# First layers of a decoder kernel: quarter-array matmuls, norms and squares on ScalarE, block scores on 128 partitions, and a new order

## The chip, the core and the metric

One core of a Trainium2 chip runs the whole program. The metric is device time in microseconds, the median of three runs. Engines: TensorE (PE), VectorE (DVE), ScalarE (ACT), GpSimd (POOL) and SyncE (SP), with 16 DMA engines behind the queues.

## What is computed

The input is `x` of 8 batches x 256 tokens x 256 features, with a context of the same shape. Five layers with different bodies come first, each `x = x + layer(layernorm(x))`; then a sixth layer, itself 6 rounds of local attention and feed-forward.

```python
x = x + _L0_attn_ref(_layernorm(x), Wq, Wk, Wv, Wo)            # a: attention over features, 16 heads
x = x + _L0_xattn_ref(_layernorm(x), ctx, ctx, gates, out_w)   # b: mLSTM cell, per-head norm at its end
x = x + _L0_ffn_ref(_layernorm(x), ...)                        # c: product-key experts + gated MLP
x = x + _L1_attn_ref(_layernorm(x), Wk, Wq, Wv)                # d: causal attention, one head
x = x + _L1_xattn_ref(_layernorm(x), ctx, mask, ...)           # e: pooled queries (blocks of 16 tokens)
x = x + _L1_ffn_ref(_layernorm(x), ...)                        # late layers: 6 x (local attention + FF)

# inside c
down = down_embed[indices]; up = up_embed[indices]             # 4 heads x 8 experts per token
w = jnp.einsum('btd,bthkd->bthk', hidden_states, down)
w = silu(w) * softmax(scores)
experts_states = jnp.einsum('bthk,bthkd->btd', w, up)
mlp = silu(h @ Wg.T) * (h @ Wu.T) @ Wd.T
return mlp + experts_states
```

## The kernel before

The kernel has two stages with a barrier of all engines between them: `first_layers` (layers a to e) and the late layers. The change touches only `first_layers`.

**Pieces and order.** `first_layers` cuts the work of one batch element `n` into named pieces: `a_q` is layer a's query projection, `c_up3` the fourth share of the experts' up-projection. For each engine a hand-written table `ORDER[engine]` lists the pieces of one step with an offset: `("c_up10", -5)` in step `s` works on batch element `s-5`. So five or six batch elements are in flight, one layer apart, and each engine runs its list strictly in that order. Nothing is scheduled at run time: an instruction that waits for a semaphore holds up everything behind it on its engine.

**The expert loop (layer c).** Each token needs 32 rows of the expert table, each 512 numbers wide (256 of `down`, 256 of `up`). They come in 16 "halves" (`HALVES`) of 4 (`HALF`) indirect DMAs, 128 rows each, so 64 gathers per batch element. For half `j`:

- POOL, `c_gather{j}` (L382): 4 indirect DMAs into buffer `j % 4` of `rows` (`RH = 4`), after `rows_used` says that half `j-4` was consumed;
- DVE, `c_dot{j}` (L1057): 4 dot products of the tokens with the `down` part;
- ACT, `c_tanh{j}` (L796), then DVE, `c_coef{j}` (L1069, L1070): the weight of each expert;
- ACT, `c_diag{j}` (L804): 4 diagonal 128x128 matrices, identity times weight;
- PE, `c_up{j}` (L601): 4 matmuls `diag x up rows`, 128x128 by 256 columns, added up in the PSUM bank `facc`.

The MLP's down-projection `c_y0`, `c_y1` (L590) adds into the same bank. When all is in, DVE `c_add` (L1089) adds `facc` to `x` and sets `c_added`, for which the next batch element's first matmul into `facc` waits. All other PE results go through a ring of 7 PSUM banks (`BANKS`, shown as `fp`).

**Norms.** DVE measures mean and variance (L881 to L886), POOL raises the variance to -1/2 (L369), DVE applies `(x - mean) * rstd` (L895, two instructions). The per-head norm in layer b squares and sums on DVE (L981, L982).

**Layer e.** The 16 pooled queries use 16 partitions: `e_w0`, `e_w1` (L671) multiply `pooled` (128x16) by 512 columns, `e_q` (L681) turns them, `e_s` (L692) makes scores on 64 partitions, softmax runs on 64 partitions x 1024 numbers (L1133 to L1144, L829), and `e_y` (L721) multiplies 16 columns of weights at a time.

**The late layers** load their weights over buffers of the first stage and work on 48 blocks (8 batch elements x 6 rounds). They already use quarter-array matmuls in one place, `scores` (L1622): 16 matmuls of 64 rows x 64 columns, over two PSUM banks.

## Time and profile before

| | us |
|---|---|
| median of 3 runs (4043.51 to 4049.5) | 4043.77 |
| profiled execution, device time | 4053.16 |
| its span, first to last instruction | 4051.4 |
| first gather of batch element 0 (start) | 106.73 |
| last gather of batch element 7 (start) | 1030.88 |
| first vector instruction of the late layers (start) | 1092.47 |

The profiled execution took 4053.16 us, 9.4 us above the median; its span is 1.8 us shorter than its own time. A record of PE is one pass; an f32 matmul shows as two records, so "x8" in a PE row is four matmuls. A PE row's duration contains the drain of the last matmul; what a piece costs the engine is the distance from its start to the start of the next row. PEclk is the granted TensorE clock as a share of full speed.

### The profile page before, as it was taken

How to read it: one execution, taken by the hardware profiler on the slowest of the kernel's cores; microseconds unless marked ns; L12 is line 12 of the kernel's file. 1: busy time of each engine (PE TensorE's matmuls, PEld its weight loads, DVE VectorE, ACT ScalarE, POOL GpSimd, SP SyncE). 2: the span in 40 equal slices, each digit the busy share in tenths (PEclk: the TensorE clock that was granted, in tenths of full speed). 3: DMA queues.
4: the chain of work that ended last, by engine and by line, in shares of the span. 5: the costliest groups of instructions: out<-in, count | busy, mean ns of one | idle time of the engine just before them, and what ended most of it. 6: DMA issues, size and time to landing. Idle time of an engine off the chain costs nothing.

```text
span 4051.4 us, 75813 instructions
## 1 busy us (share of the span) xinstructions
PE 3818.7 (94%) x25720; PEld 2768.4 (68%) x25720; DVE 2826.8 (70%) x9152; ACT 2277.3 (56%) x6594; POOL 2245.4 (55%) x2091
## 2 busy tenths in 40 slices
PE   7699999887679999999999999999999999999998
PEld 5577777665346777777777777777777777777766
DVE  4577787676367777777777777777777777777763
ACT  2333434343256667666666666666766666666663
POOL 1556565566266655555565565565555556556540
PEclk8899999999889999999999999999999999999999
DMA  3655555556200001000100001000010000000000
GB/s 118 153 152 143 150 153 145 144 160 197 62 1 6 7 4 39 18 25 7 39 14 29 6 6 37 17 29 4 7 39 14 29 6 26 17 31 13 5 7 27
DMA packets 110542, 210.95 MB, mean 52 GB/s; under 512 B 22320, under 2 KB 71504, under 8 KB 108624
## 3 DMA queue, kind: packets, MB, share of 16 engines
q0 software_dynamic: 40960, 134.25, 12.4%
q1 hardware_dynamic: 69056, 71.71, 5.5%
q8 instruction: 210, 3.44, 0.3%
q14 instruction: 172, 1.41, 0.1%
q10 hardware_dynamic: 144, 0.13, 0.0%
HBM read 191.39 MB, written 2.10 MB: 48 GB/s over the span
## 4 chain that ended last, share of the span: by engine, by line
PE 67%; issue 2%; DVE 2%; POOL 1%; ACT 1%; DMA 0%; SPq 0%; DVEq 0%; POOLq 0%; ACTq 0%
PE pj L1594 23%; PE pj L1674 12%; PE y_ps L1657 8%; PE y_ps L1683 6%; PE sc L1622 5%; PE o_ps L1648 4%; PE tp L1633 4%; PE tp L1602 4%; PE tp L1572 1%; POOL l_qk_rot L1535 1%; ACT l_probs L1753 0%; DVE l_probs L1890 0%; DVE l_qk_cos L1866 0%; POOL l_r_q L1540 0%; DMA l_xf<-l_stream 0%
## 5 line engine op out<-in xcount | busy, mean ns | idle before, releaser
L1594 PE MATMUL pj<-w_qkv,l_xT 128*128 128x512 f32 x2304 | 1063.4, 598 | 6.9 <-DMA l_qk_gain<-in_gains 3.2
L1535 POOL TENSOR_TENSOR l_qk_rot<-l_qk_cos,l_qk_sin 128x512 f32<-128x512 f32 x384 | 565.4, 1472 | 840.2 <-DVE l_qk_sin L1869 555.3
L382 POOL DMA_INDIRECT f_rows<-in_emb,f_expert x512 | 516.6, 1009 | 390.8 <-PE facc L601 189.4
L1594 PEld LDWEIGHTS pj<-w_qkv,l_xT 128*128 128x128 f32 x2304 | 413.8, 191 | 385.5 <-issue 375.8
L1753 ACT ACTIVATE l_probs<-l_probs,l_low 128x128 f32<-128x128 f32 x1536 | 594.0, 391 | 2.5 <-DVE l_low L1890 0.7
L1674 PE MATMUL pj<-l_xnT,l_w 128*128 128x256 f32 x2112 | 511.0, 387 | 2.2 <-issue 1.2
L1861 DVE TENSOR_REDUCE l_ss<-l_qk_sq 128x8 f32<-128x512 f32 x384 | 261.6, 681 | 325.0 <-ACT l_qk_sq L1740 173.0
L1890 DVE CUSTOM_DVE_ANT_0 l_probs<-sc,l_shut,l_r_q 128x128 f32<-128x128 f32 x1536 | 440.2, 344 | 54.5 <-PE tp L1633 46.6
L1718 ACT ACTIVATE l_qk_raw<-pj 128x512 f32<-128x512 f32 x384 | 227.3, 592 | 434.2 <-PE pj L1594 419.3
L1674 PEld LDWEIGHTS pj<-l_xnT,l_w 128*128 128x128 f32 x2112 | 383.9, 190 | 65.0 <-issue 17.4
L1657 PE MATMUL y_ps<-w_o,l_oT 128*128 128x256 f32 x1536 | 341.2, 380 | 3.5 <-ACT l_oT L1718 3.5
L1657 PEld LDWEIGHTS y_ps<-w_o,l_oT 128*128 128x128 f32 x1536 | 292.8, 191 | 63.9 <-issue 22.0
L1540 POOL TENSOR_TENSOR l_r_q<-l_ssm,l_minus_half 128x8 f32<-128x8 f32 x192 | 320.6, 1670 | 16.0
L1540 POOL TENSOR_TENSOR l_r_k<-l_ssm,l_minus_half 128x8 f32<-128x8 f32 x192 | 320.6, 1670 | 16.0
L1866 DVE TENSOR_TENSOR l_qk_cos<-l_qk_raw,l_rope 128x512 f32<-128x512 f32 x384 | 302.2, 787 | 0.0
L601 PE MATMUL facc<-f_rows,f_diag 128*128 128x256 f32 x1024 | 269.4, 413 | 33.0 <-ACT f_diag L804 25.9
L1921 DVE TENSOR_SCALAR l_hT<-pj,l_ff_cols 128x256 f32<-128x256 f32 (+1 forms) x282 | 135.2, 480 | 231.5 <-ACT l_gate L1781 231.5
L1753 ACT ACTIVATION_READ_ACCUMULATOR l_probs<-l_probs,l_low 128x1 f32 x1536 | 291.9, 190 | 0.0
L1683 PE MATMUL y_ps<-l_w,l_hT 128*128 128x256 f32 x1128 | 266.3, 386 | 0.7 <-DVE l_hT L1928 0.7
L1633 PEld LDWEIGHTS tp<-identity,l_probs 128*128 128x128 f32 x1536 | 180.8, 141 | 119.3 <-issue 97.0
L601 PEld LDWEIGHTS facc<-f_rows,f_diag 128*128 128x128 f32 x1024 | 206.7, 208 | 80.1 <-issue 38.0
L1633 PE MATMUL tp<-identity,l_probs 128*128 128x128 f32 x1536 | 239.6, 279 | 14.7 <-DVE l_probs L1900 5.7
(324 smaller groups left out, 7171.5 us busy)
## 6 DMA issues: line engine op xcount, KB each, us to landing
w_qkv<-in_L_ffn_Wqkv SPq DMA_DIRECT2D x12, 1024.0 KB
l_w<-in_ff_w SPq DMA_DIRECT2D x6, 1408.0 KB, 6.1
f_rows<-in_emb,f_expert POOLq DMA_INDIRECT x512
w_o<-in_L_ffn_Wo SPq DMA_DIRECT2D x6, 1024.0 KB
w_qkv<-in_L_ffn_Wqkv SPq DMA_DIRECT2D x12, 512.0 KB
l_xf<-l_stream SPq DMA_DIRECT2D x48, 128.0 KB
l_xf<-l_stream SPq DMA_DIRECT2D x48, 127.0 KB
l_w<-in_ff_w SPq DMA_DIRECT2D x6, 768.0 KB, 4.8
```

Of the source, the lines that this page charges most:

```text
L382: pool.indirect_dma_start(rows[:, j % RH, k, :], None, dram["emb"], bass.IndirectOffsetOnAxis(ap=expert[:, n % 2, at:at + 1], axis=0)).the ...
L601: last = pe.matmul(acc[:, j // (HALVES // TILES), :], diag[:, j % 2, k, :], rows[:, j % RH, k, D:2 * D], start=(first and k == 0), stop=(f ...
L1535: pool.tensor_tensor(qk_rot[:, i % ROTS, :], qk_cos[:, b, :], qk_sin[:, b, :], ALU.add).then_inc(rotated if s == 0 else pool_front, 1)
L1540: pool.tensor_tensor(inv_norm, ssm[:, b, :], minus_half[:, :], ALU.pow).then_inc(pool_front, 1)
L1594: last = pe.matmul(pj[b][:, :], xT[:, k, t * P:(t + 1) * P], w_qkv[:, k, s * INNER + c * 512:s * INNER + (c + 1) * 512], start=(k == 0), s ...
L1633: last = pe.transpose(bank[:, at:at + P], probs[:, u % 2, 2 * p + x, t * P:(t + 1) * P], ident[:, :])
L1657: last = pe.matmul(y_ps[:, t, :], oT[:, k, t * P:(t + 1) * P], w_o[:, k, :], start=(t == 0 and k == 0), stop=(t == TILES - 1 and k == HP - 1))
L1674: last = pe.matmul(pj[b][:, s * SEQ:(s + 1) * SEQ], w_1[:, k, at:at + P], xnT[:, k, :], start=(k == 0), stop=(k == KC - 1))
L1683: last = pe.matmul(y_ps[:, t, :], hT[:, f, t * P:(t + 1) * P], w_2[:, f, :], start=(f == 0), stop=(f == FC - 1))
L1753: last = nc.scalar.activation(tile, tile, ACT.Exp, bias=low[:, u % 2, at, t:t + 1], scale=-1.0, accum_out=p_sum[:, u % 2, at, t:t + 1])
L1866: nc.vector.tensor_tensor(cos, raw, table(0, 0, DH), ALU.mult)
L1890: last = nc.vector.tensor_tensor_reduce(probs[:, u % 2, at, t * P:(t + 1) * P], sc[x][:, cols], shut[:, t, :], r_q[:, par, t, h:h + 1], 3. ...
```

## The change

- **Quarter tiles for the experts.** `c_diag` makes 128x64 instead of 128x128 matrices, `pairs` (two 64x64 identities above each other) times the weight. `c_up` issues, for each pair of rows `k`, `k+1`, four matmuls of 64 rows x 64 columns instead of two of 128x128. Row half `i` adds into its own bank `acc[i]`; `c_y` splits its output columns the same way. The result then lies in two banks, where the matmuls with `s = 1` have swapped the token halves.
- **A fold.** ACT `c_fold` copies both banks into `folding` once all of `c_y` and `c_up` are done; PE `c_fold` adds them with two 512-column matmuls against `pairs`; DVE `c_add` adds the result to `x`. The second accumulator takes one bank, so `BANKS` is 6.
- **Norms.** DVE makes `shift = -mean * rstd` (one small instruction), ACT applies `Identity(scale=rstd, bias=shift)`, two instructions per norm. The copies `a_k` and `d_k` move from DVE to ACT. The squares of layer b become eight `Square` activations with a sum each.
- **Layer e on 128 partitions.** `e_w` and `e_y` use four column tiles of 32, scores and softmax run on 128 partitions x 512 numbers.
- **Constants.** POOL makes `pairs`, zeroes two strips and copies `unpool` to three more quadrants before its first piece.
- **Order.** All five tables are new.

```diff
-    BANKS = 7
+    BANKS = 6
...
-        diag = sb("diag", [P, 2, HALF, P])
+        diag = sb("diag", [P, 2, HALF, HP])
...
-                    for k in range(HALF):
-                        last = pe.matmul(acc[:, j // (HALVES // TILES), :], diag[:, j % 2, k, :], rows[:, j % RH, k, D:2 * D],
-                                         start=(first and k == 0), stop=(final and k == HALF - 1))
+                    for k in range(0, HALF, 2):
+                        for s in range(2):
+                            for i in range(2):
+                                rows_at, out_at = slice(i * HP, (i + 1) * HP), slice((i ^ s) * HP, (i ^ s) * HP + HP)
+                                last = pe.matmul(acc[i][out_at, j // (HALVES // TILES), :], diag[rows_at, j % 2, k + s, :], rows[rows_at, j % RH, k + s, D:2 * D],
+                                                 start=((first_up if s else first) and k == 0), stop=(final and k == HALF - 2), skip_group_check=True)
                     last.then_inc(rows_used, 1)
...
+            def c_fold(n):
+                pe.wait_ge(c_copied, n + 1)
+                s = Slot("c_fold", n)
+                wait(pe, s.taken, s.before)
+                for i in range(2):
+                    last = pe.matmul(s.bank[i * HP:(i + 1) * HP, :], pairs[:, :], folding[:, i, :, :].rearrange("p t d -> p (t d)"), start=True, stop=True)
...
-                    for k in range(KC):
-                        last = pe.matmul(s.bank[0:NB, :], pooled[:, k, :], e_wq[:, k, i * 512:(i + 1) * 512], start=(k == 0), stop=(k == KC - 1))
+                for k in range(KC):
+                    for g in range(4):
+                        last = pe.matmul(s.bank[g * QUAD:(g + 1) * QUAD, 0:SEQ], both[:, k * NB:k * NB + QUAD], e_wq[:, k, g * 256:(g + 1) * 256],
+                                         start=(k == 0), stop=(k == KC - 1), skip_group_check=True)
...
+            def c_fold(n):
+                act.wait_ge(m_used[0], n + 1)
+                act.wait_ge(m_used[1], n + 1)
+                act.wait_ge(rows_used, HALVES * (n + 1))
+                wait(act, ps_full, Slot("e_pT", n - 1).full if n > 0 else 0)
+                for i in range(2):
+                    last = F(folding[:, i, :, :], acc[i][:, :, :], ACT.Copy)
+                last.then_inc(c_copied, 1)
...
+                    for t in range(TILES):
+                        last = F(norm_out(s, n)[:, t, :], xall[:, n, t, :], ACT.Identity, scale=rstd[:, t:t + 1], bias=shift[s][:, t:t + 1])
...
+                for th in range(TILES * H4):
+                    last = F(b_sq[:, th, :], b_u[:, th, :], ACT.Square, accum_out=b_mean[:, th:th + 1])
```

One line of PE's table in the middle of a step, of before and of the change:

```diff
-        ("c_up5", -4), ("b_h0", -3), ("e_w0", -5), ("b_h1", -3), ("e_w1", -5), ("c_up6", -4), ("e_q", -5), ("a_hT", -1), ("b_cT", -2), ("e_s0", -5),
+        ("c_up5", -4), ("e_q", -5), ("e_s0", -5), ("e_s1", -5), ("c_y1", -4), ("c_up6", -4), ("e_pT", -5), ("e_cT", -4), ("e_o", -5), ("c_up7", -4),
```

What that does on PE, in the middle of a step, where layer e's queries (L671, after: L710) and scores (L692, after: L730) stand among the experts' `c_up` (L601, after: L629). Before:

```order
L671 MATMUL fp<-f_e_wq,f_pooled 16x512 x2
L601 MATMUL facc<-f_rows,f_diag 128x256 x4
L681 MATMUL fp<-identity,f_e_p 128x16 x8
L410 MATMUL fp<-identity,f_h_ad 128x128 x4
L410 MATMUL fp<-identity,f_ctx_b 128x128 x4
L692 MATMUL fp<-f_e_kT,f_e_qT 64x256 x4
L601 MATMUL facc<-f_rows,f_diag 128x256 x8
```

And in the changed kernel:

```order
L710 MATMUL fp<-f_e_wq,f_pooled 32x256 x8
L629 MATMUL facc<-f_rows,f_diag 64x256 x8
L719 MATMUL fp<-identity,f_e_p 128x128 x2
L730 MATMUL fp<-f_e_kT,f_e_qT 64x256 x4
L614 MATMUL facc<-w_qkv,f_mT 64x256 x16
L629 MATMUL facc<-f_rows,f_diag 64x256 x8
L740 MATMUL fp<-identity,f_e_p 128x128 x4
```

One `c_up` is now eight matmuls of 64 rows and columns instead of four whole ones, the turns of the next batch elements are gone from between query and score, and `c_y1` stands there.

The end of the accumulation on PE, where the last `c_up` of a batch element meets the MLP (L578, after: L601) and the first `c_y` of the next (L590, after: L614). Before:

```order
L601 MATMUL facc<-f_rows,f_diag 128x256 x4
L578 MATMUL fp<-f_hT_c,w_qkv 128x256 x4
L601 MATMUL facc<-f_rows,f_diag 128x256 x8
L578 MATMUL fp<-f_hT_c,w_qkv 128x256 x4
L590 MATMUL facc<-w_qkv,f_mT 128x256 x8
L601 MATMUL facc<-f_rows,f_diag 128x256 x4
```

And in the changed kernel:

```order
L629 MATMUL facc<-f_rows,f_diag 64x256 x8
L601 MATMUL fp<-f_hT_c,w_qkv 128x256 x8
L629 MATMUL facc<-f_rows,f_diag 64x256 x8
L601 MATMUL fp<-f_hT_c,w_qkv 128x256 x4
L639 MATMUL fp<-f_e_p,f_pairs 64x512 x2
L614 MATMUL facc<-w_qkv,f_mT 64x256 x16
L629 MATMUL facc<-f_rows,f_diag 64x256 x8
```

The fold (L639) stands between the last MLP piece and the next `c_y0`.

The same place on ACT, where the last diagonals of a batch element (L804, after: L845) are made. Before:

```order
L804 ACTIVATE f_diag<-identity,f_coef 128x128 x4
L791 ACTIVATE f_sm_e<-f_sm_d 128x64
L768 ACTIVATE f_g_f<-f_g_raw 4x256
L769 ACTIVATE f_g_e<-f_g_raw 4x256
L771 ACTIVATE f_g_e<-f_g_e 4x256
L772 ACT_TABLE_LOAD
```

And in the changed kernel:

```order
L832 ACTIVATE f_sm_e<-f_sm_d 128x64
L845 ACTIVATE f_diag<-f_pairs,f_coef 128x64 x4
L855 ACTIVATE f_e_p<-facc 128x512 x2
L837 ACTIVATE f_tanhs<-f_dots 128x4
L845 ACTIVATE f_diag<-f_pairs,f_coef 128x64 x4
L864 ACTIVATE f_mT<-fp 128x256 x4
L884 ACTIVATE f_h_ad<-x_all,f_shift_d,f_rstd_d 128x256 x2
```

ACT's copy of the two banks (L855, into a buffer shared with layer e) now stands directly behind the last diagonals, and the next batch element's tanh, diagonals and MLP halves are queued behind it.

## Rows read from the trace of the kernel before

**Rows 1.** The page: busy time, share of the span and instructions of each engine.

```profile
PE 3818.7 (94%) x25720; PEld 2768.4 (68%) x25720; DVE 2826.8 (70%) x9152; ACT 2277.3 (56%) x6594; POOL 2245.4 (55%) x2091
```

**Rows 2.** Stretches: start:end and length, busy us (instructions) by engine, PEclk, DMA, GB/s.

```profile
core 0: us, PE busy (x) PEld busy (x) DVE busy (x) ACT busy (x) POOL busy (x), PEclk, DMA share, GB/s
222.00:930.00 708.00, 647.52 (x3206) 502.99 (x3205) 525.74 (x2157) 273.37 (x826) 422.83 (x423) 0.95 0.56 149
930.00:1031.00 101.00, 75.65 (x332) 56.87 (x330) 52.15 (x225) 33.74 (x113) 64.25 (x66) 0.90 0.74 207
1041.00:1092.00 51.00, 31.30 (x127) 18.18 (x127) 15.26 (x35) 7.80 (x22) 1.39 (x2) 0.80 0.00 0
1293.00:4051.00 2758.00, 2733.81 (x20218) 1957.94 (x20215) 1969.79 (x5827) 1793.99 (x5144) 1536.33 (x1370) 1.00 0.06 18
```

**Rows 3.** Timeline of POOL, gathers: start, us, line, op, tiles, [idle before <-releaser].

```profile
106.73 1.22 POOL L382 DMA_INDIRECT f_rows<-in_emb,f_expert  x1 [24.89 <-DVE f_expert L1043]
...
221.54 1.10 POOL L382 DMA_INDIRECT f_rows<-in_emb,f_expert  x1 [2.61 <-PE facc L601]
...
481.15 0.95 POOL L382 DMA_INDIRECT f_rows<-in_emb,f_expert  x1 [0.30 <-issue]
482.41 0.95 POOL L382 DMA_INDIRECT f_rows<-in_emb,f_expert  x1 [0.31 <-issue]
...
929.71 1.02 POOL L382 DMA_INDIRECT f_rows<-in_emb,f_expert  x1 [0.19 <-issue]
...
1030.88 1.11 POOL L382 DMA_INDIRECT f_rows<-in_emb,f_expert  x1 [0.30 <-issue]
```

**Rows 4.** Waits in 222 to 930 us: engine, tile, line <- releaser: total us, times, longest.

```profile
POOL f_rows L382 <- PE facc L601: 156.3, 47, 7.6
...
POOL f_rows L382 <- remote: 20.9, 9, 2.6
```

**Rows 5.** Timeline of PE in a step at full clock (630 to 705 us).

```profile
632.06 1.89 PE L601 MATMUL facc<-f_rows,f_diag 128*128 128x256 f32 x8
633.79 1.00 PE L535 MATMUL fp<-f_ctx_one,f_b_c 128*128 128x65 f32 x8
634.72 1.89 PE L671 MATMUL fp<-f_e_wq,f_pooled 128*16 128x512 f32 x4
636.54 0.44 PE L544 MATMUL fp<-f_ctx_one,f_b_c 128*128 128x65 f32 x2
...
661.26 3.63 PE L721 MATMUL fp<-f_e_wo,f_e_o 128*16 128x256 f32 x16
664.82 0.66 PE L410 MATMUL fp<-identity,f_h_be 128*128 128x128 f32 x4
```

**Rows 6.** Timeline of PE in the late layers, around the quarter-array matmuls L1622.

```profile
1500.63 1.89 PE L1674 MATMUL pj<-l_xnT,l_w 128*128 128x256 f32 x8
1502.45 1.10 PE L1622 MATMUL sc<-l_kT,l_qT 64*64 64x128 f32 x32
1503.49 0.66 PE L1633 MATMUL tp<-identity,l_probs 128*128 128x128 f32 x4
```

**Rows 7.** Groups in 222 to 930 us: busy us, mean ns of one | idle before.

```profile
L895 DVE TENSOR_SCALAR f_h_be<-x_all,f_mv_e,f_rstd_e 128x256 f32<-128x256 f32 x12 | 4.5, 417 | 1.3 <-issue 1.3
...
L1137 DVE TENSOR_TENSOR f_e_p<-f_e_p,f_shut 64x1024 f32<-64x1024 f32 x6 | 7.3, 1218 | 0.2
...
L982 DVE TENSOR_REDUCE f_b_mean<-f_pair_buf 128x8 f32<-128x512 f32 x6 | 4.1, 686 | 0.2
```

**Rows 8.** The same groups, of ACT: diagonals and layer e's exponentials.

```profile
L804 ACT ACTIVATE f_diag<-identity,f_coef 128x128 f32<-128x128 f32 x380 | 120.9, 390 | 78.4 <-DVE f_coef L1070 39.9 <-issue 20.9 <-PE facc L601 17.5
...
L829 ACT ACTIVATE f_e_p<-f_e_p,f_e_neg 64x256 f32<-64x256 f32 x24 | 11.9, 497 | 3.1 <-DVE f_e_neg L1139 3.1
```

**Rows 9.** Timelines of DVE and PE from the last accumulation to the barrier.

```profile
1040.97 0.69 DVE L1089 TENSOR_TENSOR x_all<-facc,x_all 128x512 f32<-128x512 f32 x1 [3.56 <-PE facc L601]
...
1064.46 5.11 PE L671 MATMUL fp<-f_e_wq,f_pooled 128*16 128x512 f32 x8 [0.83 <-issue]
...
1083.99 5.60 PE L721 MATMUL fp<-f_e_wo,f_e_o 128*16 128x256 f32 x16 [0.37 <-ACT f_e_o L757]
...
1092.47 0.96 DVE L1823 TENSOR_SCALAR l_stream<-x_all,entry_mv,entry_rstd 128x256 f32<-128x256 f32 x1 [0.55 <-PEq L116]
```

**Rows 10.** Timeline of POOL at the start: the last constants, then its first piece.

```profile
8.10 0.85 POOL L332 TENSOR_SCALAR_AFFINE_SELECT f_unpool<-f_unpool 16x256 f32<-16x256 f32 x2
...
9.58 0.72 POOL L369 TENSOR_TENSOR f_rstd_a<-f_var_eps_a,f_minus_half 128x2 f32<-128x2 f32 x1 [0.18 <-POOL f_g_raw L337]
```

More of the change, by code:

```diff
@@ L251, in last_before @@
             earlier = [c for event, c in PS_COUNT.items() if event[0] in readers.split() and c < PS_COUNT[name, n]]
+            earlier += [PS_COUNT[reader, n - 1] for reader in readers.split() if n > 0 and reader[0] == name[0]]
             return max(earlier) + 1 if earlier else 0
@@ L589, in down @@
                         for i in chunks:
-                            last = pe.matmul(acc[:, t, :], mT[:, i, t * P:(t + 1) * P], c_wd[:, i, :], start=(first and t == 0 and i == chunks[0]),
-                                             stop=(final and t == TILES - 1 and i == chunks[-1]))
+                            for j in range(2):
+                                last = pe.matmul(acc[j][j * HP:(j + 1) * HP, t, :], mT[:, i, t * P + j * HP:t * P + (j + 1) * HP], c_wd[:, i, :],
+                                                 start=(first and t == 0 and i == chunks[0]), stop=(final and t == TILES - 1 and i == chunks[-1]), skip_group_check=True)
                     last.then_inc(m_used[half], 1)
@@ L691, in scores @@
                     for half in range(2):
-                        last = pe.matmul(s.bank[0:4 * NB, half * SEQ:(half + 1) * SEQ], e_qT[r, half, :], e_kT[r, half, :], start=True, stop=True)
+                        last = pe.matmul(s.bank[half * DH:(half + 1) * DH, 0:SEQ], e_qT[r, half, :], e_kT[r, half, :], start=True, stop=True)
                     last.then_inc(ps_full, 1)
@@ L719, in e_y_ @@
                 wait(pe, s.taken, s.before)
-                for c in range(8):
-                    last = pe.matmul(s.bank[0:NB, 0:D], e_o[:, c * NB:(c + 1) * NB], e_wo[:, c, :], start=(c == 0), stop=(c == 7))
+                for h in range(2):
+                    for g in range(4):
+                        c = 2 * g + h
+                        last = pe.matmul(s.bank[g * QUAD:(g + 1) * QUAD, 0:D], e_o[:, c * NB:c * NB + QUAD], e_wo[:, c, :], start=(h == 0), stop=(h == 1), skip_group_check=True)
                 last.then_inc(ps_full, 1)
@@ L1125, in each @@
             def each(x, k):
[L1126 removed]
+                return x[:, :].rearrange("p (a n) -> p a n", a=1).broadcast_to([P, k, SEQ])
             def e_s(n):
```

215 lines of the change are left out of this document (127 added, 88 removed), and 31 rows, old and new, of the table ORDER.

## The prediction

> **What bounds the kernel now.** The page first: PE is busy 94% of the span [rows 1]. That is a mean over two stages, so the stretches come next. From 1293 to 4051 us, the late layers, PE is busy 2733.8 of 2758 us at full clock; in 222 to 930 us it is busy 647.5 of 708 at a clock of 0.95, DVE 525.7, ACT 273.4, POOL 422.8 [rows 2]. The change touches only the stage that ends at 1092.47 us [rows 9]; the late layers behind the barrier keep their code, and I take their 2959 us as fixed.
>
> In the first stage the gathers are one unbroken sequence of 8 rounds of 64: round 0 starts at 106.73 us, round 1 at 221.54, round 7 at 929.71, the last gather at 1030.88 [rows 3]. So the stage is 106.7 us of filling, 114.8 for round 0, six rounds of (929.71 - 221.54) / 6 = 118.0, 101.2 for round 7, and 61.6 of draining. What sets 118.0? POOL, if nothing stops it, issues a gather each 1.26 us (481.15 to 482.41 [rows 3]): 80 us for 64. In the six rounds it waits 156.3 us for PE's `c_up` and 20.9 for a releaser that the profile can't name [rows 4]. Without the wait for PE a round would be (708.2 - 156.3) / 6 = 92.0 us: POOL's floor. PE is busy 647.5 / 6 = 107.9 us of each 118 (drains included), DVE 87.6, ACT 45.6 [rows 2]. The DMA engines are loaded 0.56, and 0.74 in round 7, where they move 207 GB/s instead of 149: they are no bound [rows 2]. So PE's in-order stream holds the gather ring, with 26 us per round between today's time and the next floor.
>
> **The change, part by part, per round, at full clock.**
>
> *`c_up`.* One costs 1.73 us now (632.06 to 633.79 [rows 5]), four matmuls of 256 columns at 0.43; a round has 16, 27.7 us. After, it is eight matmuls on four quarter tiles. If four run side by side at the pace of one, it costs 2 x 0.43 = 0.87. The nearest row is the late layers' L1622: 16 quarter matmuls of 128 columns in 1.04 us (1502.45 to 1503.49 [rows 6]), 0.26 per four, where a whole matmul of 128 columns would take 0.43 / 2 = 0.22. That is 1.2 times ideal, at a size where starting an instruction weighs twice as much as at 256 columns. Bounds 0.87 and 1.05; I take 0.90, since twice the columns should hide the start. 16 x (1.73 - 0.90) = 13.3 us less (10.9 to 13.8). It differs from L1622 in one thing: it adds to what the bank holds; that case is a rival below.
>
> *`e_w` and `e_y`.* `e_w` costs 2 x 1.82 us (634.72 to 636.54 is one of its two parts), `e_y` 3.56 (661.26 to 664.82) [rows 5]. Each becomes eight matmuls of 256 columns, four column tiles side by side: 0.87, say 0.9. That is 2.7 less each. Scores, turns and probabilities of layer e change by some tenths each way; taken as nothing.
>
> *`c_y`* streams as many columns as before, two tiles at a time: no change. *The fold* adds two matmuls of 512 columns on two column tiles: 0.9 more.
>
> *Going in and out of tiles.* The four matmuls ahead of L1622 take 1.82 us (1500.63 to 1502.45 [rows 6]) where four of the same size take 1.73 [rows 5]: 0.09 for the way in. About 20 times per round (16 `c_up`, `c_y`, fold, `e_w`, `e_y`) that is 1.8 us; 0 if it hides, 3.6 if the way out costs as much. The Trainium skill says (TensorEngine Tiling (Array Packing), Key Properties) that changing the tiling mode drains the array. That speaks against scattering `c_up` singly among whole matmuls, as this order does; the trace agrees as far as the 0.09 us in front of L1622 goes. Without a drain the sum below would be 17.8 instead of 16.0 us.
>
> *Sum on PE:* 13.3 + 2.7 + 2.7 - 0.9 - 1.8 = 16.0 us. The clock is 0.95 [rows 2], so the work takes about 5% longer than at full clock: 16.8, taken as 17. PE then needs some 91 of the busy 107.9.
>
> *DVE* gives away five norms of two instructions of 0.417 us, three copies, the square and the sum of layer b (0.686 each), and half of each of layer e's passes (1.218 for 1024 numbers) [rows 7]: about 10 of its 87.6 us. It isn't the bound: worth nothing of itself, but its waits shrink. *ACT* takes ten norm instructions at some 0.5, two copies, eight squares with their sums and two fold copies, about 10 us, and gives back 64 diagonals half as wide (0.497 us for 256 columns and 0.390 for 128 make 0.05 for 64) and half the exponentials [rows 8], about 5. At 51 of 100 us it isn't full, but its queue is longer in front of each tanh and diagonal. *POOL* issues the same gathers.
>
> *Waits added.* ACT's fold waits for the last `c_up`; queued behind it are the next batch element's tanh, diagonals and an MLP half, for which the next `c_up` waits. PE's next `c_y0` waits for two copies of about 0.6 us instead of one DVE add of 0.69 [rows 9] that stood in the same place, behind one MLP piece of 1.73 us that covers most of it. Each norm gains a hop POOL to DVE to ACT, some 0.5 us, covered in the steady rounds by other batch elements. One bank less shortens PE's lead. I leave these at nothing in the forecast and in the second rival.
>
> **Sum over the stage.** Six rounds at 118.0 - 17 = 101, still above POOL's 92: 102 us. Round 0 has fewer pieces between: 12. Round 7 is at 101.2, with POOL waiting little: 7. The fill grows: POOL's constants end at 9.58 us and the first norm waits for them [rows 10]; memsets, two selects (two of 256 columns take 0.85) and three copies add about 3 us, hops and squares 2 more: -5. The drain from 1040.97 to 1092.47 is one batch element alone [rows 9]: `e_w` 5.11 to 1.7 and `e_y` 5.60 to 1.8 (at half clock), layer e's three long DVE passes 0.5 less each, two exponentials 1.0, against the fold and hops of 3: 9 less with the last two `c_up`. Total 102 + 12 + 7 - 5 + 9 = 125 us. The profiled span would be 4051.4 - 125 = 3926; from the median, 4043.8 - 125 = **3919 us**, taking it that the profiled run's 9.4 us above the median are the same in both.
>
> **Rivals.**
> *POOL's floor is reached.* The order is new on all engines and DVE is relieved; if `c_up` is never late, rounds are 92: six times 26, round 0 20, round 7 12, fill and drain as above: 192 us less, 3852. For it: PE would need 91 busy us of 92, drains included, and 26 us of waiting is all PE's. Against: a PE that must be busy all the time and still answer at once.
> *Half comes back.* For: ACT waits 39.9 us for coefficients and 17.5 for PE in six rounds [rows 8], so part of a round is the chain gather, dot, tanh, coefficient, diagonal, `c_up`, which small tiles hardly shorten; ACT's queue is longer, a bank is gone, and a PE with gaps is granted less clock (0.90 at 75.7 busy of 101 us, 0.95 at 91% [rows 2]). Then a round loses 8.5 us: 51 + 6 + 4 - 5 + 9 = 65, 3979.
> *Slower: quarter tiles that add up don't overlap.* L1622 starts a fresh sum each time; here four tiles read and write two banks of running sums. If they run one by one, `c_up` costs 8 x 0.43 = 3.46 us, 27.7 more per round, `e_w` and `e_y` stay as they are, fold and switching add 2.7: 30 x 8 = 243, 4287 us. It turns the sign where a `c_up` costs 1.73 + 2.7 / 16 = 1.90 us, with `e_w` and `e_y` unchanged. Against it: a whole matmul also adds in its bank, at the same 0.43.
> *No change:* the new order loses what tiles win. For it nothing but the number of moved pieces.
>
> **Chances.** Forecast (3880 to 3945) 0.52; POOL's floor (3840 to 3880) 0.19; half back (3945 to 4000) 0.21; no change 0.02; slower 0.06. The range leaves out the outer ends of the two middle rivals and the last two cases: 3850 to 3985. A change of 0.2%, 8 us, is about what a measurement of this kernel can tell from none: faster 0.92, same 0.02, slower 0.06.
>
> **What would show it.** In the changed kernel's trace: `c_up` start to next start at 0.87 to 1.05 us (over 1.7: the third rival); gathers of one round 101 us apart (92: the first; 108 or more: the second); POOL's wait for PE down from 26 to about 9 us per round; first gather at about 112 us; late layers 2959 us from barrier to end; the drain 42 us. The forecast fails if the late layers move, if the fill grows by more than 10 us, or if another engine takes PE's place.

## The result and the profile after

The changed kernel takes **4015.4 us** (median of 9 runs, 4007.5 to 4025.1) against 4049.9 us of the kernel before beside it (10 runs, 4043.5 to 4053.9): a ratio of 0.992, 95% interval 0.991 to 0.993. The forecast was 3919 us in a range of 3850 to 3985. The direction is right; of 125 forecast microseconds 33 to 35 came. The two profiled executions lie further apart, 43.4 us (spans of 4051.4 and 4008.0): the one before took 3 us more than its kernel's median of 4049.9, the one after 6 us less than 4015.4. The tables and rounds below are read from these two.

First the page of the changed kernel, as in [rows 1], then the stretches as in [rows 2]: six rounds, the last round, the drain, the late layers.

```profile
PE 3741.9 (93%) x27016; PEld 2644.0 (66%) x27016; DVE 2758.2 (69%) x9072; ACT 2305.6 (58%) x6802; POOL 2238.5 (56%) x2099
```

```profile
216.50:894.50 678.00, 585.10 (x4187) 406.07 (x4186) 478.23 (x2106) 290.46 (x980) 415.90 (x422) 0.90 0.60 157
894.50:991.50 97.00, 65.38 (x485) 40.05 (x485) 46.82 (x215) 30.92 (x112) 63.44 (x65) 0.83 0.82 209
1006.00:1051.00 45.00, 25.97 (x127) 18.09 (x125) 10.61 (x31) 9.36 (x23) 1.39 (x2) 0.69 0.00 0
1237.00:4007.00 2770.00, 2746.87 (x20326) 1967.36 (x20324) 1981.21 (x5858) 1804.83 (x5180) 1544.59 (x1377) 1.00 0.06 18
```

PE lost busy time, as forecast in kind: it is busy 97.5 us of each of the six rounds where it was busy 107.9; the forecast had 91. But the round shrank by 5.0 us only, and the granted clock fell from 0.95 to 0.90. The starts of the rounds, read from the gathers as in [rows 3]:

| part of the first stage, us | before | after | forecast change | change |
|---|---|---|---|---|
| first gather | 106.7 | 113.7 | +5 | +7.0 |
| round 0 | 114.8 | 102.7 | -12 | -12.1 |
| six rounds | 6 x 118.0 | 6 x 113.0 | -102 | -30.1 |
| round 7 | 101.2 | 97.0 | -7 | -4.1 |
| last gather to late layers | 61.6 | 59.6 | -9 | -2.0 |
| late layers | 2958.9 | 2956.9 | 0 | -2.0 |

One term carries the miss: the six steady rounds. What PE does there is told by its timeline, a step of the changed kernel (the columns of [rows 5]):

```profile
602.51 1.07 PE L710 MATMUL fp<-f_e_wq,f_pooled 128*32 128x256 f32 x16
603.52 1.09 PE L629 MATMUL facc<-f_rows,f_diag 64*64 64x256 f32 x16
605.38 0.44 PE L719 MATMUL fp<-identity,f_e_p 128*128 128x128 f32 x2 [0.77 <-issue]
608.30 1.23 PE L730 MATMUL fp<-f_e_kT,f_e_qT 64*64 64x256 f32 x8 [2.48 <-ACT f_e_qT L904]
609.46 4.83 PE L614 MATMUL facc<-w_qkv,f_mT 128*64 128x256 f32 x32
614.22 1.09 PE L629 MATMUL facc<-f_rows,f_diag 64*64 64x256 f32 x16
615.24 0.66 PE L740 MATMUL fp<-identity,f_e_p 128*128 128x128 f32 x4
...
617.63 1.09 PE L629 MATMUL facc<-f_rows,f_diag 64*64 64x256 f32 x16
619.60 1.09 PE L629 MATMUL facc<-f_rows,f_diag 64*64 64x256 f32 x16 [0.88 <-ACT f_diag L845]
623.58 1.12 PE L433 MATMUL fp<-identity,f_hc 128*128 128x128 f32 x4 [2.89 <-issue]
624.63 1.93 PE L761 MATMUL fp<-f_e_wo,f_e_o 128*32 128x256 f32 x16
628.80 2.08 PE L769 MATMUL fp<-f_e_y,f_unpool 128*128 128x256 f32 x4 [2.24 <-ACT f_e_y L798]
...
642.04 1.89 PE L451 MATMUL fp<-f_ctxT_e,f_e_wk 128*128 128x256 f32 x8
643.77 1.89 PE L442 MATMUL fp<-w_o,f_hT_ad 128*128 128x256 f32 x8
645.59 1.09 PE L629 MATMUL facc<-f_rows,f_diag 64*64 64x256 f32 x16
```

A single `c_up` (L629) takes 1.02 us from start to next start (614.22 to 615.24): four quarter tiles that add into running sums do work side by side. Where two stand in a row, both together take 1.89:

```profile
545.72 1.96 PE L629 MATMUL facc<-f_rows,f_diag 64*64 64x256 f32 x32
547.61 0.62 PE L516 MATMUL fp<-f_hT_b,f_gate_w 128*36 128x256 f32 x2
```

So the second one adds 0.87, twice the 0.43 of a whole-array matmul of 256 columns, and what is left of the 1.02, some 0.16 us, is paid once for the way into and out of the tiles.

`e_w` (L710) takes 1.01 us for both parts. But from 602 to 631 us PE stands still ahead of five of the rows shown, and what follows a gap is often slow: `c_y` (L614) takes 4.8 us here, with a granted clock of 0.50 between 609.5 and 611 us. Its eight whole-array matmuls took 3.6 ([rows 5] has `e_y`, with as many of the same size), and in the new form it takes 3.55 wherever the clock is full, so the forecast "no change" holds for it. `e_y` (L761) takes 1.9, at a clock of 0.50.

The waits of POOL and PE in 216.5 to 894.5 us, as in [rows 4]:

```profile
POOL f_rows L405 <- PE facc L629: 104.0, 40, 6.4
POOL f_rows L405 <- issue: 103.1, 328, 2.1
POOL f_rows L405 <- remote: 30.0, 16, 2.6
POOL f_rstd_e L392 <- DVE f_var_eps_e L963: 13.4, 4, 4.4
...
PE fp L433 <- ACT f_hc L884: 14.4, 5, 4.5
PE fp L451 <- issue: 11.0, 4, 4.3
PE facc L629 <- issue: 8.1, 13, 1.2
PE facc L629 <- ACT f_diag L845: 7.7, 6, 2.7
PE fp L719 <- ACT f_e_p L798: 6.7, 3, 2.3
PE fp L730 <- ACT f_e_qT L904: 6.4, 6, 2.5
PE fp L639 <- ACT f_e_p L855: 6.0, 1, 6.0
```

POOL still waits 17 us a round for `c_up` (26 before, 9 forecast), although PE is idle for longer than before. PE's new waits are spread over ScalarE's results: layer c's normalization (`f_hc`), diagonals, layer e's copies. PE's busy time went from 647.5 to 585.1 us in the six rounds (10.4 less per round) and the rest from 60.5 to 92.9 (5.4 more per round): the 5.0 us of the table. The time at the half clock rose from 72 to 139 us; 67 us more at half speed are up to 34 us of busy time, 5.6 a round, that a full clock would not have needed.

### The profile page after: what moved, and what is told of

It reads as the page before. It is cut to its first block, busy times and chain, and to the rows that moved or that the text cites. A ratio compares the mean times of both kernels' runs of the same rounds, so it can differ in the third digit from the quotient of the medians.

```text
span 4008.0 us, 78634 instructions
## 1 busy us (share of the span) xinstructions
PE 3741.9 (93%) x27016; PEld 2644.0 (66%) x27016; DVE 2758.2 (69%) x9072; ACT 2305.6 (58%) x6802; POOL 2238.5 (56%) x2099
## 4 chain that ended last, share of the span: by engine, by line
PE 68%; issue 2%; DVE 2%; POOL 1%; ACT 1%; DMA 0%; SPq 0%; DVEq 0%; POOLq 0%; ACTq 0%
PE pj L1657 23%; PE pj L1737 12%; PE y_ps L1720 8%; PE y_ps L1746 6%; PE sc L1685 5%; PE o_ps L1711 4%; PE tp L1696 4%; PE tp L1665 4%; PE tp L1635 1%; POOL l_qk_rot L1598 1%; ACT l_probs L1816 0%; DVE l_probs L1953 0%; POOL l_r_q L1603 0%; DVE l_qk_cos L1929 0%; DMA l_xf<-l_stream 0%
## 5 line engine op out<-in xcount | busy, mean ns | idle before, releaser
L405 POOL DMA_INDIRECT f_rows<-in_emb,f_expert x512 | 505.6, 988 | 334.8 <-issue 136.4
L1608 POOL TENSOR_TENSOR l_qk_rot<-l_qk_rot,l_r_k 128x512 f32<-128x512 f32 x192 | 242.3, 1262 | 15.0
L1665 PEld LDWEIGHTS tp<-identity,l_qk_rot 128*128 128x128 f32 x1536 | 188.6, 143 | 88.9 <-issue 68.0
```

The lines of the kernel that those rows point to most:

```text
L405: pool.indirect_dma_start(rows[:, j % RH, k, :], None, dram["emb"], bass.IndirectOffsetOnAxis(ap=expert[:, n % 2, at:at + 1], axis=0)).the ...
L1665: last = pe.transpose(bank[:, m * P:(m + 1) * P], qk_rot[:, i % ROTS, m * P:(m + 1) * P], ident[:, :])
```

## The experiments

Each time is a median; ratios are to runs of the kernel before on the same chip, with 95% intervals. A ratio difference of 0.001 is 4.0 us. The theories at the start: (1) the work that moved to ScalarE makes PE wait; (2) the gaps cost clock; (3) the new order or the missing bank; (4) the gathers.

### Small tiles alone, and everything but the small tiles

The kernel before with this part alone (its fold stands in front of `c_y0`, with layer c's addition from the fold's bank):

```diff
-    BANKS = 7
+    BANKS = 6
-        ("c_m7", -4), ("c_y0", -4), ("c_up0", -4), ...
+        ("c_m7", -4), ("c_fold", -5), ("c_y0", -4), ("c_up0", -4), ...
-        diag = sb("diag", [P, 2, HALF, P])
+        diag = sb("diag", [P, 2, HALF, HP])
```

> The order, the normalizations, the squares, the block scores of the kernel before, with one part of the change alone: quarter tiles for c_up, the two-half c_y, the fold and its copy, and one bank less. Theory 1 (the small tiles deliver, and what ate the gain is the rest of the change: hops and squares on ScalarE, and the new order): rounds near 118.0 - 11 = 107 us, time 4050 - 8 x 11 = about 3960, faster than the changed kernel's 4015. Theory 2 (TensorE's own work was no longer what a round waits for as soon as 16 us are gone, whatever the order): rounds of 113 us or more, 4010 to 4030. Theory 3 (one bank less and the wait for the fold cost as much as the tiles give, in an order not made for them): 4040 or above.

And the changed kernel without it (`c_y` and the diagonals are whole again too; the fold stays and reads the one accumulator twice):

```diff
-                    for k in range(0, HALF, 2):
-                        ...
+                    for k in range(HALF):
+                        last = pe.matmul(acc[0][:, j // (HALVES // TILES), :], diag[:, j % 2, k, :], rows[:, j % RH, k, D:2 * D],
+                                         start=(first and k == 0), stop=(final and k == HALF - 1))
```

> The changed kernel with c_up and c_y as whole-array matmuls again, into one accumulator, with 128-wide diagonals; the fold stays and reads that one accumulator twice, so that layer c's contribution is doubled, and e_y's buffer lies in a part of b_c. TensorE gets about (1.73 - 1.03) x 16 = 11 us a round of work back. Theory 1 (TensorE's work is still on the path in the changed kernel, the loss is elsewhere): rounds 124 us, time about 4100. Theory 2 (a round of the changed kernel waits for chains of VectorE, ScalarE and GpSimd, and TensorE idles 21 us of it): much of the 11 us goes into the idle time, rounds 113 to 117 us, time 4015 to 4045.

Measured: tiles in the old order 4072.5 us, ratio 1.007 (1.005 to 1.009): 28 us **slower** than before. The changed kernel with whole-array matmuls 4034.3, ratio 0.998 (0.996 to 0.999): against the changed kernel's 0.992, tiles in the new order are worth 0.0056, 23 us (about 9 either way), where the work taken off PE at the full clock is 16 x (1.73 - 1.02) x 8 = 91 us. PE's busy time differs by less between the two, 620.2 to 585.1 us in six rounds or 5.9 a round, since the time at the half clock goes from 79 to 139 us. The narrower diagonals also take ScalarE from 309.9 to 290.5 us, so a part of the 23 us may be its. So PE's work is worth at most a quarter of what I set it at, in an order searched for it, and less than nothing in the other. The tiles alone, six rounds, by stretch and PE's waits:

```profile
219.00:939.00 720.00, 607.12 (x4201) 408.88 (x4202) 527.62 (x2165) 260.75 (x842) 423.31 (x423) 0.93 0.54 147
```

```profile
PE facc L616 <- ACT f_diag L828: 19.7, 11, 2.3
PE fp L588 <- DVEq L1114: 18.1, 15, 1.9
PE fp L429 <- DVEq L1114: 13.9, 4, 3.9
PE fp L420 <- DMA f_ctx_one<-in_ctx: 13.4, 5, 3.6
```

PE is busy 40 us less than in [rows 2], and the stretch is 12 us longer: PE waits for diagonals (1.7 us in the kernel before), for banks that VectorE hands back (DVEq; none before), and for a context that SyncE loads, as it did before (10.8).

### The missing bank

```diff
-    BANKS = 7
+    BANKS = 6
```

> The kernel before with 6 PSUM banks to go round instead of 7, and nothing else. If the missing bank is what the small tiles paid for in the old order (4072 in place of 3960): 4100 or above. If it was the fold, its copy and their waits: 4050 to 4060.

Measured: 4061.0 us, ratio 1.002 (1.001 to 1.003), 8 us. The bank has a price, which my forecast left at nothing; it is not the whole of the tiles' 28. The fold and its waits are the likely rest; no run has them alone.

### What moved to ScalarE

```diff
+                    for t in range(TILES):
+                        last = V.tensor_scalar(norm_out(s, n)[:, t, :], xall[:, n, t, :], mv[:, t, 0:1], rstd[:, t:t + 1],
+                                               ALU.subtract, ALU.mult)
+                    last.then_inc(normed[s], 1)
```

> The changed kernel with the normalization of all five layers back on VectorE as one instruction per tile from mean and factor, at the place in VectorE's order where the shift stood (a's at the place behind c_dot2); ScalarE's norm pieces do nothing. Theory 1 (the added hop over ScalarE makes the transposes of TensorE late, 14.4 us of waiting before c_hT and more after d_hT and e_hT in six rounds): idle time of TensorE falls by 3 us a round, time about 3990. Theory 2 (chains of dot, tanh, coefficient, diagonal and c_up set the round, and VectorE carries them): VectorE gets 5 x about 0.7 us of work more in a round, time 4015 to 4035. Theory 4 (gathers set it): 4015, nothing moves.

Squares back on VectorE, in front of `b_spread`:

```diff
+                chain.link(V.tensor_tensor(b_sq[:, :, :], b_u[:, :, :], b_u[:, :, :], ALU.mult))
+                chain.link(V.tensor_reduce(b_mean[:, :], b_sq[:, :, :], AX, ALU.add))
```

> The changed kernel with layer b's squares and their sum back on VectorE in front of b_spread, from and to 32-bit data, and none on ScalarE. Theory 1 (ScalarE's queue is what makes e_w, e_q and the diagonals late; the squares stand ahead of e_exp and c_tanh7): the wait of 10 us before e_q and some of the 14 us before c_up go, time 4005. Theory 2 (VectorE carries the dots): 2 to 3 us a round more on VectorE, time 4020 to 4035.

Both together, and then layer c's normalization alone:

> The changed kernel with both the five normalizations and layer b's squares back on VectorE: tiles, fold, block scores and order of the change stay. Alone, the one gave 3992 and the other 3986 against 4015 of the changed kernel. Theory 1 (each keeps ScalarE's queue short at a place of its own): the gains add up, 4015 - 23 - 29 = 3963. Theory 2 (both free the same stretch, e_w to e_pT and what follows, and VectorE's dots become late in turn): no better than one alone, 3985 to 3995.

> The changed kernel with layer c's normalization alone back on VectorE, the other four on ScalarE. Half of the wait behind c_hT theory: c_hT ends the round (its query, scores and picks give the next round's gathers), so this one hop carries most of the 23 us that all five gave: 3995. Otherwise (the four other hops and the load on ScalarE's queue): 4010 to 4015.

| back on VectorE | us | ratio | 95% interval | against the changed kernel |
|---|---|---|---|---|
| nothing (the changed kernel) | 4015.4 | 0.992 | 0.991 to 0.993 | |
| five normalizations | 3991.9 | 0.986 | 0.984 to 0.989 | -22 us |
| squares | 3985.9 | 0.984 | 0.982 to 0.986 | -32 us |
| both | 4004.2 | 0.989 | 0.988 to 0.991 | -10 us |
| layer c's normalization | 4008.9 | 0.991 | 0.989 to 0.993 | not told from 0 |

Two parts of the change cost more than they gave, and **the version with the squares on VectorE beats both kernels**, by 1.6% and 0.8%. Squares on ScalarE are eight pairs of instructions, the second a read of the sum, between `e_q` and `e_exp` in its queue; in the six rounds of the changed kernel:

```profile
L845 ACT ACTIVATE f_diag<-f_pairs,f_coef 128x64 f32<-128x64 f32 x384 | 101.5, 337 | 95.7 <-issue 84.2 <-DVE f_coef L1146 11.3
...
L891 ACT ACTIVATE f_b_sq<-f_b_u 128x64 bf16<-128x64 f32 x48 | 11.5, 243 | 0.3 <-DVE f_b_u L1053 0.3
L891 ACT ACTIVATION_READ_ACCUMULATOR f_b_sq<-f_b_u 128x1 f32 x48 | 9.1, 189 | 0.0
```

20.6 us in six rounds, 3.4 a round, for two VectorE instructions of 0.69 us [rows 7]. But both together are 22 us slower than the squares alone, outside of both of my expectations. So the costs don't add up, and neither a busier nor a lighter VectorE is the rule. My reading is that in-order queues have to meet, and that an order searched for one set of durations fits another by luck; no run shows that directly. Layer c's normalization alone is a caution for reading waits: PE waits 14.4 us for `f_hc` in six rounds, and giving that norm back is worth nothing that can be told. What the new order and layer e's block scores are worth by themselves was not measured: whole tiles in the new order hold both, with the norms and squares on ScalarE.

### The clock

```diff
+                for _ in range(times):
+                    pe.matmul(s.bank[:, :], ident[:, :], c_wq[:, 0, :], start=True, stop=True)
```

> The changed kernel with matmuls whose results nobody reads, [128x128] by [128x512], placed where TensorE has to wait: 3 before c_hT, 2 before e_q and 3 before d_q in a round. 8 of them are 8 x 0.85 us = 7 us a round at the full clock and twice that at half. Clock theory (each gap sends TensorE to half its clock for what follows, and 143 us at the half clock between 200 and 900 us against 68 in the kernel before ate the gain): the granted clock of the rounds rises from 0.90 to 0.95 and above and the time falls to 3980 to 4005 in spite of the added work. Chain theory (the clock falls because TensorE waits, and costs little since what it waits for is on other engines): time 4015 to 4060.

Measured: 4023.8 us, ratio 0.993 (0.991 to 0.995). The clock of the six rounds rose from 0.90 to 0.94 and the half-clock time fell from 139 to 85 us, while PE's busy time grew by 23 us (585.1 to 607.8); the time is 5 us above the changed kernel's, not told from 0. So 54 us less at the half clock paid for the added work and no more. The lower clock is mostly a consequence of waiting. The other side is as telling: about 7 us of matmuls more on PE in each round, at the full clock, cost next to nothing.

### The gathers

Half of the gathers are left out here, in either kernel and in both halfway kernels:

```diff
-                    for k in range(HALF):
+                    for k in range(HALF if n == 0 and j < RH else HALF // 2):
                         at = j * HALF + k
                         pool.indirect_dma_start(rows[:, j % RH, k, :], ...
```

> The changed kernel with only 2 of the 4 gathers of each half-group after the first use of each of the buffers, so that half of the expert rows are stale ones; everything else is computed as before. GpSimd loses 32 of 64 issues a round, about 30 us of its 68 busy us, and the rows arrive earlier. If GpSimd's issues and the arrival of the rows set the round (the third way of the prediction, a floor of 92 to 96 us): rounds of 100 us or less, time below 3920. If the chains of VectorE, ScalarE and TensorE set it: rounds 110 to 113 us, 3990 to 4015.

> The kernel before with 2 of the 4 gathers of each half-group after the first use of each buffer, as in the run of the changed kernel that came to 3890 with rounds of about 98 us; half of the expert rows are stale. Theory 5 (TensorE's work bounds the kernel before, and in the changed kernel the loop of gather, dot, coefficients, diagonals, c_up and the next gather into the same buffer has taken its place): rounds 113 to 118 us, 4005 to 4050, so that between the two kernels with light gathers nearly the whole forecast gain of 125 us stands. Theory 6 (the loop of gathers bounded the kernel before just as much, and TensorE's 91% busy was work that spread into the waits): it falls as far as the changed kernel did, by 125 us, to about 3925.

> The kernel before with the small tiles, the fold and one bank less (which gave 4072 with all gathers), and 2 of the 4 gathers of each half-group. Theory 5: with the gathers light the 11 to 13 us of TensorE a round come out: about 100 us below the kernel before with light gathers. Theory 3 (the missing bank and the waits of the fold took the gain): no more than 30 us below it, or above it.

> The changed kernel with whole-array c_up and c_y (fold reading one accumulator twice), 4034 with all gathers, and 2 of the 4 gathers of each half-group. Against the changed kernel with light gathers (3890) the difference is what small tiles are worth where gathers do not bound: Theory 5: 8 rounds by 8 to 11 us, 3955 to 3980. Theory 6: 20 us as with all gathers, 3910.

| kernel | all gathers: us, ratio | half of them: us, ratio | difference |
|---|---|---|---|
| before | 4049.9, 1 | 3936.7, 0.972 | -115 us |
| small tiles, old order | 4072.5, 1.007 | 3985.3, 0.985 | -90 us |
| whole tiles, new order | 4034.3, 0.998 | 3913.7, 0.966 | -127 us |
| changed | 4015.4, 0.992 | 3890.3, 0.962 | -123 us |

(Intervals are 0.001 to 0.0025 either way.) No other edit brings the time down so far, and it does so in the kernel before as well. Its six rounds come down from 118.0 to 104.6 us. Here is a stretch of them, then the same for the changed kernel with half the gathers (98.0 a round):

```profile
212.00:840.00 628.00, 620.73 (x3207) 490.52 (x3206) 520.23 (x2156) 272.68 (x826) 234.70 (x231) 0.99 0.32 89
```

```profile
207.40:795.40 588.00, 542.03 (x4193) 386.23 (x4190) 474.65 (x2108) 290.40 (x981) 229.40 (x231) 0.96 0.33 95
```

With light gathers the kernel before is what I took it for: PE busy 620.7 of 628 us at a clock of 0.99, its largest wait 2.2 us. That is TensorE as the bound, at 104.6 us. With all gathers it stands at 118.0: 13 us a round above that. PE is 91% busy there all the same, since a lower clock stretches its work over part of the wait: 72 us at the half clock instead of 17, which is the 4.5 us a round that PE is busy longer; the other 9 are idle. And with light gathers the changed kernel still turns only 6.6 us of the round's 13 us of saved PE work into time (104.6 to 98.0; PE's busy time falls from 103.5 to 90.3 a round). About half of it is the tiles': with whole-array matmuls in the new order a round is 101.3 us, PE busy 98.0 of it at a clock of 0.99.

Read down instead of across, the table says what the gathers are not. In the new order the small tiles give about 20 us with either number of gathers, and in the old order they lose 28 us with all of them and some 50 with half. So the gathers cost every kernel here much the same, 90 to 127 us, and it isn't they that kept the tiles' work from turning into time. With light gathers the tiles in the old order show the same waits of PE as with all, at 112.5 us a round with PE busy 98.3:

```profile
PE facc L616 <- ACT f_diag L828: 20.4, 14, 2.3
PE fp L588 <- DVEq L1114: 18.6, 16, 1.7
PE fp L429 <- DVEq L1114: 18.1, 5, 3.9
```

Of my two expectations there, the one with TensorE as the next bound, 100 us below the kernel before, was off by 150; the other held, that the missing bank and the waits of the fold take the gain.

Whether the transfer counts or the issue:

```diff
-                        pool.indirect_dma_start(rows[:, j % RH, k, :], None, dram["emb"],
+                        pool.indirect_dma_start(rows[:, j % RH, k, :] if n == 0 and j < RH else rows[:, j % RH, k, 0:D], None,
+                                                dram["emb"] if n == 0 and j < RH else dram["emb"].rearrange("e (h d) -> (e h) d", h=2),
```

> The changed kernel with all 64 gathers a round, but of half a row each (256 of 512 numbers, 128 KB instead of 256) after the first use of each buffer, from rows of half the length, so that the rows are other ones. It splits what half the gathers gave (4015 to 3890): if GpSimd's issues are what the loop waits for, the time stays at 4000 to 4015; if it is the transfer, it falls to 3890 to 3920.

Measured: 3998.7 us, ratio 0.987 (0.985 to 0.990): 19 us for half of the bytes, 123 for half of the gathers. It is mostly their number. GpSimd's queue is the likely place, where each takes 1.26 us in an order that also holds seven other small pieces; no run separates the time on that queue from what else comes with each gather.

### The other two engines

Half of the dots, then half of the diagonals left stale:

```diff
-                    for k in range(HALF):
+                    for k in range(HALF if n == 0 and j < 2 else HALF // 2):
                         last = V.tensor_tensor_reduce(rows[:, j % RH, k, 0:D], ...
```

> The changed kernel with 2 of the 4 dot products of each half-group, the other coefficients stale after the first two. VectorE loses 32 x 0.42 = 13 us a round. If VectorE carries the round as TensorE was thought to: 8 x 13 = 100 us less, 3915. If it is one of four engines that the round waits for in turn, as TensorE proved to be (11 us off it gave 2.5): 8 x 3 to 8 x 5, 3975 to 3990.

> The changed kernel with 2 of the 4 diagonals of each half-group made anew, the others stale. ScalarE loses 32 x 0.33 = about 10 us a round. If ScalarE's queue is what the round waits for (squares off it gave 29 us, norms off it 23): 8 x 8 = 65 us less, 3950. If as with TensorE: 3985 to 4000.

Measured: 3988.9 us, ratio 0.985 (0.984 to 0.987), and 3996.6, 0.987 (0.985 to 0.988). With the busy times of the changed kernel's six rounds one gets what a microsecond of each engine is worth:

| engine, what was taken off | work off, 8 rounds | time off | per us |
|---|---|---|---|
| TensorE, small tiles (with narrower diagonals) | 91 us | 23 us | 0.25 |
| VectorE, 32 dots of 0.45 | 115 us | 26 us | 0.23 |
| ScalarE, 32 diagonals of 0.26 | 68 us | 22 us | 0.32 |
| GpSimd, 248 gathers of 1.26 in all | 312 us | 123 us | 0.39 |

(Dots: 139.8 + 30.9 us for 381 in the six rounds; diagonals: 101.5 us for 384.) Each time off is uncertain by about 9 us. No engine of this stage is worth near 1. By these errors GpSimd's price is above TensorE's and VectorE's and not told from ScalarE's. That the round is set by four in-order engines in turn is how I read this; no run follows the chain itself.

### A deeper ring

If the loop from `c_up` back to the next gather holds the round, more buffers should help. Eight of half a row fit; dot and `c_up` read the same half row, so the result is another one:

```diff
-    RH = 4
+    RH = 8
-        rows = sb("rows", [P, RH, HALF, 2 * D])
+        rows = sb("rows", [P, RH, HALF, D])
```

> The changed kernel with 8 buffers of half a row (256 numbers) instead of 4 of a whole row: 64 gathers a round from rows of half the length, and dot and c_up both read the one half, so the result is another one. Against the changed kernel with half rows in 4 buffers (3999): if the loop back from c_up to the next gather holds the round (GpSimd waits for c_up for 104 us of the six rounds in the changed kernel, 17 a round), that wait goes and a round falls to 96 to 100 us, 3880 to 3910. If GpSimd's own issue time, or the order of the other engines, holds it: 3980 to 4000.

Measured: 4254.0 us, ratio 1.049 (1.047 to 1.051), 255 us slower than half rows in four buffers, and far outside of both expectations. POOL's waits in the six rounds, its timeline in a burst, and PE's at the same time:

```profile
POOL f_rows L405 <- DVE f_expert L1117: 127.1, 6, 23.7
POOL f_rows L405 <- issue: 112.0, 378, 0.3
POOL f_rstd_e L392 <- DVE f_var_eps_e L963: 107.4, 6, 20.9
```

```profile
428.71 0.95 POOL L405 DMA_INDIRECT f_rows<-in_emb,f_expert  x1 [0.30 <-issue]
429.96 0.95 POOL L405 DMA_INDIRECT f_rows<-in_emb,f_expert  x1 [0.30 <-issue]
```

```profile
430.68 0.38 PE L442 MATMUL fp<-w_o,f_a_oT 128*128 128x256 f32 x1 [1.72 <-issue]
432.10 0.38 PE L442 MATMUL fp<-w_o,f_a_oT 128*128 128x256 f32 x1 [1.04 <-issue]
432.82 0.59 PE L442 MATMUL fp<-w_o,f_a_oT 128*128 128x256 f32 x1 [0.35 <-issue]
434.21 0.78 PE L442 MATMUL fp<-w_o,f_a_oT 128*128 128x256 f32 x1 [0.81 <-issue]
```

In the six rounds no POOL wait for PE is left, as expected; one of 22.3 us stands ahead of round 7. Instead PE, in the middle of a group of eight equal rows, stands still after each, waiting for nothing that the trace names. Gathers were being issued back to back. Summed over PE's timeline (idle time between two matmuls of one line and tile, with no releaser) this is 121.2 us in 158 places in the six rounds; in the kernel before it is 0, in the changed one 10.5 us in 22 places. Between 220 and 880 us it is 101 us, and none of it falls where fewer than four gathers were issued in the 8 us before; 80 us fall where six or seven were. Over the six rounds such dense stretches are 34% of the time and hold 109 of the 121 us. They are not enough by themselves: in the kernel before they are 15% of the time, without one standstill. Two more runs:

> The run with 8 half-row buffers (4254), but with whole-array c_up and c_y, that is, with the changed kernel's order and about 160 TensorE matmuls a round fewer; dot and c_up read the same half row. If the standstills of TensorE need its many small instructions and bursts of gathers together: they mostly go (under 20 us in six rounds), and the ring of 8 then shows what it is worth: 3930 to 4000. If bursts of gathers alone stop TensorE, whatever its instructions: standstills over 80 us, 4200 or more.

> The run with 8 half-row buffers (4254), but a gather waits for the c_up of five half-groups before, not eight (the changed kernel: four; with half rows 3999). If the loop from c_up back to the gather costs the round several us and bursts are what spoiled the deeper ring: 3960 to 3990. If any run ahead adds standstills of TensorE: 4010 to 4100.

| | us | ratio | round | standstills in six rounds |
|---|---|---|---|---|
| half rows, 4 buffers, 4 ahead | 3998.7 | 0.987 | 109.9 | 12.8 us |
| 5 ahead | 4102.0 | 1.014 | 126.1 | 52.7 us |
| 8 ahead | 4254.0 | 1.049 | 147.3 | 121.2 us |
| 8 ahead, whole-array matmuls | 4210.2 | 1.039 | 140.5 | 61.6 us |

Already one gather group more ahead costs 103 us (the last three have eight buffers, the first has four; no run has eight buffers and four ahead, so the layout of the buffers is not excluded). Whole-array matmuls halve the standstills, so small tiles seem to count, but a deeper ring brings them without small tiles as well; my two expectations for that run were both too simple. The standstills are some 18 of the 37 us a round that 8 ahead loses; the clock (350 us at the half level, 117 with four ahead) and GpSimd's `rstd` steps, which now wait for VectorE behind the gathers, are the rest, which I didn't separate.

## Why the prediction was wrong

**The bound: wrong, and this is the failed step.** "So PE's in-order stream holds the gather ring, with 26 us per round between today's time and the next floor." From it 16 us less on PE became 17 us less per round, one for one. The runs show another price: the small tiles, 91 us of PE's work at the full clock, gave 23 us in the new order and lost 28 in the old one. The kernel before is at 104.6 us a round when PE does hold it; at 118.0 with all gathers it is 13 us above that, and those weren't PE's to give. Nor was 92.0 shown to be a floor: it takes one engine's wait off and leaves all others as they are, and no run reached it (with eight buffers POOL's wait for PE is gone from the six rounds, and a round is 147.3). PE's own term was mis-sized too: 17 us of busy time forecast, 10.4 measured, most of the gap being clock. What holds the round in PE's place stays open. The number of gathers costs all four kernels 90 to 127 us, but the tiles give no more without that load.

**Small tiles: mechanism right, size off.** They overlap, so the slower rival (4287) is out. (Its turning point is worked out wrong: with `e_w` and `e_y` unchanged the sign turns at 1.73 - 2.7 / 16 = 1.56 us a `c_up`, not at 1.90.) A single `c_up` takes 1.02 us, the upper part of my bounds (0.87 to 1.05); the 0.90 I took is 16 x 0.12 = 1.9 us a round too low. `e_w` takes 1.01 for the forecast 0.9. `e_y` takes 1.93, twice the forecast, behind a gap and at the half clock. I had read 1.2 times ideal from L1622 as the tiles' pace. Two `c_up` in a row, 1.89 us, show that the pace is ideal and that the excess is the way in and out: 0.16 us within the 1.02, besides 0.09 ahead of it (1.82 us for the group ahead of a `c_up`, 643.77 to 645.59; 1.73 for the one before it, 642.04 to 643.77). The Trainium skill says (TensorEngine Tiling (Array Packing), Key Properties) that a change of tiling mode drains the array. The trace agrees with a cost each time: some 0.25 us where I had 0.09, 5 us a round for 20 of them instead of 1.8. By the same rows two `c_up` side by side cost 0.16 less than two single ones, and the order leaves most of them single. The term is still too small to explain the miss.

**Left at nothing: wrong.** A bank is worth 8 us (six banks), the normalizations on ScalarE 22, the squares 32, though not in sum. The text had said that ScalarE isn't full and covered each hop "by other batch elements". PE's waits for ScalarE's `f_hc`, `f_diag`, `f_e_qT`, 28.5 us in the six rounds, show the cover gone in part.

**The rival "half comes back"** named the right mechanisms (chain, queue of ScalarE, bank, clock) but took them as half: it lost 8.5 of 17 us and gave 3979. The changed kernel lost 12 of 17. It deserved the larger chance, and a lower end. "POOL's floor is reached" (3852) is out by the rounds of 113, though gathers were what brought the time down furthest when halved.

**The frame.** Round 0 came as forecast (-12); its term was a guess from "fewer pieces", and no run tests it, so that may be luck. Fill +7 for +5. The drain gave 2 for 9. Its last part did shorten (51.5 us from layer c's addition to the late layers before [rows 9], 45.0 after, at a clock of 0.69 over the stretch), but from the last gather to the addition it went from 10.1 to 14.6 us: the fold and its copies stand there alone. Late layers unchanged, as taken.

## What to carry to other kernels

A busy share of 91% and a waiting neighbour don't prove a bound: halve the neighbour's work first, and see whether the busy engine then stands at 99% and what the round is there; that gap is what the favoured engine can't give. Then repeat the change under the lighter load: if it gives no more there, the neighbour isn't what swallowed it. In a stage of in-order queues like this one a saved microsecond was worth a quarter to four tenths of itself, and a hop onto another engine's queue cost more than its duration. Where small tiles stand among whole-array matmuls, put their groups side by side. When a change bundles a saving with moves that pay for it, run it without each move: here leaving the squares where they were gave as much again as the whole change.

## What the runs showed of the hardware

Four f32 matmuls of 256 columns on quarter-array tiles (64x64), adding into two running banks, take 0.43 us at the full clock, as long as one whole-array matmul of 256 columns; a group of them among whole-array matmuls costs some 0.25 us more, 0.09 ahead of it and 0.16 in its own 1.02. `c_y` took 3.55 us at full clock and 4.8 with a granted clock of 0.50 in its first part. Gathers issued back to back, 1.26 us apart, go with standstills of TensorE of 0.3 to 2 us between matmuls when the ring is five or eight deep, and that deeper ring is slower, not faster. The granted clock was 0.80 over the six rounds with eight buffers. What makes TensorE stand still is open. The page of every run lists queues of the kind "instruction" among the DMA queues; with eight buffers their 68 packets of the six rounds cover 6% of the time, and 9 of 134 standstills of over 0.15 us touch one, no more than chance would give, so the trace doesn't support a wait behind those packets.
